# Larger ScalarE bursts at other slots, and one state product moved from GpSimd to VectorE, in a selective scan kernel

## The diff under test

Five tables and two bursts of ScalarE change. The gate's four blocks are made in one burst per sequence, at slot 4, 2, 2 and 4 of steps 0, 4, 8 and 12. The silu of the next sequence's u is made as two and two blocks, at slot 5 of the second and slot 4 of the third step of a sequence; it was three and one, both at slot 4. The softplus of step 12 moves from slot 0 to 2, and the statistics of steps 4, 8 and 12 from slot 3 to 5. GpSimd makes the C products of pairs 0 and 4 in steps 4 and 8 (they were 0 and 2), and in step 11 those of 0 and 2 (they were 0, 2 and 4).

```diff
@@ -57,12 +57,13 @@
 TENSOR_CONV = (5, 6, 7, 8, 9)
 SUM_ORDERS = {(0,): (1, 0, 2, 3, 4, 5, 6, 7), (0, 2): (1, 0, 3, 2, 4, 5, 6, 7), (0, 2, 4): (1, 0, 3, 2, 5, 4, 6, 7),
               (0, 4): (1, 0, 2, 3, 5, 4, 6, 7)}
-POOL_C = ((0, 4), (0,), (0, 2), (0, 2), (0, 2), (0, 2), (0, 2), (0, 2, 4), (0, 2), (0, 2, 4), (0, 2), (0, 2, 4), (0, 2),
+POOL_C = ((0, 4), (0,), (0, 2), (0, 2), (0, 4), (0, 2), (0, 2), (0, 2, 4), (0, 4), (0, 2, 4), (0, 2), (0, 2), (0, 2),
           (0, 2), (0, 2), (0, 2))
-SOFTPLUS_SLOTS = (2, 2, 2, 2, 0, 2, 2, 2, 0, 2, 2, 2, 0, 2, 2, 2)
-GATE_SLOTS = ((4, 6), (2, 5), (2, 5), (2, 5))
+SOFTPLUS_SLOTS = (2, 2, 2, 2, 0, 2, 2, 2, 0, 2, 2, 2, 2, 2, 2, 2)
+GATE_SLOTS = (4, 2, 2, 4)
+SILU_SLOTS = {1: 5, 2: 4}
 C_LAG = 3
-STATS_SLOTS = (5, 3, 5, 3, 3, 3, 3, 3, 3, 3, 3, 3, 3, 3, 3, 3)
+STATS_SLOTS = (5, 3, 5, 3, 5, 3, 3, 3, 5, 3, 3, 3, 5, 3, 3, 3)
 TENSOR_RESIDUAL = (0, 1, 2, 6, 8)
 FIRST_FILL = (6, 0, 2, 2, 3)
 IDLE_FILL = {(0, -1): 14, (0, 3): 3, (1, 3): 4, (3, 3): 4, (4, 1): 3, (5, 6): 2, (7, 6): 2, (8, 1): 2, (8, 6): 2, (9, 6): 2,
@@ -691,12 +692,12 @@
                     act.wait_ge(d_dtu, (b - 1) * KB)
                 act.activation(u[:, b % 2, first:last], acc[:, first:last], ACT.Silu).then_inc(u_done, last - first)
 
-            def gate_half(b, half):
+            def gate_batch(b):
 
                 act.wait_ge(g_nb, (b + 1) * KB)
-                if b > 0:
-                    act.wait_ge(gated, b * KB - 1 + half)
-                for k in range(half * (KB // 2), (half + 1) * (KB // 2)):
+                for k in range(KB):
+                    if b > 0 and k in (0, KB - 1):
+                        act.wait_ge(gated, b * KB - (1 if k == 0 else 0))
                     act.activation(gate[:, k, :], x1_block(b, k), ACT.Silu, bias=g_r[:, 2, k:k + 1],
                                    scale=g_r[:, 1, k:k + 1]).then_inc(g_done, 1)
 
@@ -839,13 +840,13 @@
                         minus_mean(g_mv, b + 1, k, g_scratch, g_mean)
                     if j == 3 and s - 1 in TENSOR_RESIDUAL:
                         x1_evac(s - 1)
-                    if k == 0 and j in GATE_SLOTS[b]:
+                    if k == 0 and j == GATE_SLOTS[b]:
                         act.preload_act_table_set("silu_and_others")
-                        gate_half(b, GATE_SLOTS[b].index(j))
+                        gate_batch(b)
                         act.preload_act_table_set("natural_log_exp_and_others")
-                    if j == 4 and k in (1, KB - 2) and b + 1 < BATCH:
+                    if j == SILU_SLOTS.get(k) and b + 1 < BATCH:
                         act.preload_act_table_set("silu_and_others")
-                        silu_blocks(b + 1, *((0, KB - 1) if k == 1 else (KB - 1, KB)))
+                        silu_blocks(b + 1, (k - 1) * (KB // 2), k * (KB // 2))
                         act.preload_act_table_set("natural_log_exp_and_others")
                     if j == STATS_SLOTS[s] and is_g:
                         var_sum(g_mv, b + 1, k, g_scratch, g_mean, s + 1, g_var)
```

## The computation

```python
x = silu(conv(in_proj(ctx)) + conv_b)
dt, B, C = split(x_proj @ x);  dt = softplus(dt_proj @ dt + dt_b)
for t in range(512):                       # per channel d and state n
    state = state * exp(dt[t] * A) + dt[t] * u[t] * B[t]
    y[t] = sum_n(state * C[t])
y = (y + D * x) * silu(layernorm(x_in))    # the gate
x = x_in + y
out = x + layernorm(x) @ sum(factors) / sqrt(8) + bias
```

## Baseline

| what | value |
| --- | --- |
| time, median of 3 runs | 481.11 us (479.55 to 481.75) |
| the profiled execution: its own time, its span | 481.48 us, 479.7 us |
| busy: PE, DVE, ACT, POOL | 438.1, 451.2, 363.0, 429.4 us |
| POOL's product with C, waiting for DVE's scan | 13.4 us in 7 waits |
| POOL's product with C, one | 2394 ns |
| DVE waiting for POOL's inputs | 0.5 us in 1 wait |
| chain of work that ended last | POOL 39%, DVE 18%, issue 18%, PE 15% |
| 15 loads of the softplus table and 15 back | 1283 ns each |

### Its profile

One profiled execution on the slowest core, in us unless ns is written; L12 is line 12 of the kernel. 1 busy time (PEld: TensorE's weight loads), 2 busy tenths in 40 slices (PEclk: granted clock), 3 DMA queues, 4 the chain that ended last, 5 costly groups with the idle time before them and its releaser, 6 DMA issues.

```text
span 479.7 us, 4156 instructions
## 1 busy us (share of the span) xinstructions
PE 438.1 (91%) x1119; PEld 187.4 (39%) x1132; DVE 451.2 (94%) x324; ACT 363.0 (76%) x595; POOL 429.4 (90%) x226
## 2 busy tenths in 40 slices
PE   8998798899999779899989798899989998989996
PEld 5242342434433243433434243343434443334432
DVE  5798899999999999999999997999998999999996
ACT  4678795887689798796899879697899876654422
POOL 4369999899999999997999979798999969999982
PEclk9999899999999969999999889999999999999999
DMA  5799746339992000100793000000495000000002
GB/s 193 260 350 359 198 81 142 51 78 217 292 362 77 1 0 0 53 15 0 239 412 122 0 23 0 1 23 0 118 396 237 1 22 23 22 22 22 2 0 88
DMA packets 16848, 53.97 MB, mean 113 GB/s; under 512 B 1828, under 2 KB 2084, under 8 KB 15800
## 3 DMA queue, kind: packets, MB, share of 16 engines
q1 hardware_dynamic: 15384, 45.14, 26.3%
q0 software_dynamic: 1152, 8.39, 8.7%
q10 hardware_dynamic: 288, 0.18, 0.1%
HBM read 49.24 MB, written 4.46 MB: 112 GB/s over the span
## 4 chain that ended last, share of the span: by engine, by line
POOL 39%; DVE 18%; issue 18%; PE 15%; DMA 5%; ACT 3%; SPq 2%; POOLq 0%; DVEq 0%
POOL h L1103 30%; DVE dA L956 12%; POOL h L1096 6%; PE y L528 6%; DMA b_rep<-bc_scratch 4%; DVE h L956 3%; DVE h L962 2%; PE work L406 2%; POOL dtu L1089 2%; PE work L516 1%; SPq L339 1%; ACT dA L786 1%; PE dA L432 1%; PE y L618 1%; SPq L334 1%
## 5 line engine op out<-in xcount | busy, mean ns | idle before, releaser
L1103 POOL TENSOR_TENSOR h<-b_rep,dtu 128x1024 f32<-128x1024 f32 x127 | 303.7, 2440 | 12.3 <-DMA b_rep<-bc_scratch 11.5
L528 PE MATMUL y<-h,ident 128*128 128x512 f32 x508 | 242.4, 615 | 30.9 <-DVE h L962 28.1
L956 DVE TENSOR_TENSOR_SCAN dA<-dA,h 128x1024 f32<-128x1024 f32 x94 | 214.9, 2287 | 13.8 <-ACT dA L786 13.3
L786 ACT ACTIVATE dA<-dt,a_neg 128x512 f32<-128x512 f32 x256 | 165.6, 680 | 76.2 <-DVE h L962 62.2
L528 PEld LDWEIGHTS y<-h,ident 128*128 128x128 f32 x508 | 94.6, 194 | 165.1 <-issue 107.2
L962 DVE TENSOR_TENSOR h<-dA,c_rep 128x1024 f32<-128x1024 f32 x93 | 113.4, 1219 | 2.1
L1096 POOL TENSOR_TENSOR h<-h,c_rep 128x1024 f32<-128x1024 f32 x34 | 81.4, 2394 | 13.5 <-DVE h L956 13.4
L956 DVE TENSOR_TENSOR_SCAN h<-dA,h 128x1024 f32<-128x1024 f32 x34 | 77.5, 2278 | 0.1
L516 PE MATMUL work<-fsum,xnT 128*128 128x512 f32 x64 | 28.8, 592 | 0.0
L406 PE MATMUL work<-ctx_sb,w_in 128*128 128x512 f32 x60 | 28.1, 598 | 0.3 <-DMA ctx_sb<-ctxT 0.3
L930 DVE SCALAR_TENSOR_TENSOR acc<-work,chan,acc 128x511 f32<-128x511 f32 (+2 forms) x30 | 21.6, 730 | 1.3 <-ACT acc L665 1.2
(11 more groups left out here) (130 smaller groups left out, 397.4 us busy)
## 6 DMA issues: line engine op xcount, KB each, us to landing
b_rep<-bc_scratch SPq DMA_DIRECT2D x32, 512.0 KB, 9.6
c_rep<-bc_scratch SPq DMA_DIRECT2D x32, 512.0 KB, 9.7
fsum<-factors POOLq DMA_DIRECT2D x8, 1024.0 KB, 8.1
x<-x SPq DMA_DIRECT2D x4, 1024.0 KB, 7.6
out<-x SPq DMA_DIRECT2D x16, 256.0 KB, 2.0
ctx_sb<-ctxT SPq DMA_DIRECT2D x3, 512.0 KB, 5.5
ctx_sb<-ctxT SPq DMA_DIRECT2D x2, 256.0 KB, 4.4
w_in<-w_inT SPq DMA_DIRECT2D x1, 384.0 KB, 5.2
```

Source lines behind the costliest of these rows:

```text
L528: mm = pe.matmul(y[:], ident[:], h[:, (s * PAIRS + j) % H_RING, i, :], start=False, stop=(j == sum_order(s)[-1] and i == 1))
L786: act.activation(dA[:, j % 2, i, :], dt[:, k % 2, :], ACT.Exp, scale=a_neg[:, k, 2 * j + i:2 * j + i + 1]).then_inc(exp_done, 1)
L956: dve.tensor_tensor_scan(pair if on_pool(s * PAIRS + j) else decay, decay, pair, 0.0, ALU.mult, ALU.add).then_inc(scanned, 1)
L1103: pool.tensor_tensor(h[:, (s * PAIRS + j) % H_RING], b_rep[:, j], dtu[:, k % 2, :].unsqueeze(1).to_broadcast([P, 2, L]), ALU.mult).then_in ...
```

## Expected

The prediction took VectorE to set the pace, with waits for ScalarE's decays. Its terms, -2.6 - 1.0 - 1.5 - 0.4 + 1.2 = -4.3 us, cut to about three quarters, -3.2, gave 477.9 us, range 475.2 to 481.2.

## Timing with the edit

The kernel needs nearly the same time, 0.47% less.

The changed kernel takes 479.01 us, the median of 16 runs (477.38 to 481.49), against 481.06 us (479.55 to 483.71): a ratio of 0.9953, 95% interval 0.9933 to 0.9972, so 2 us less and clear of noise. Its profiled execution took 479.65 us, with a span of 477.8 us.

The account below looks back on a forecast made before the run.

Parts of the forecast that it names:

- What bounds the kernel: Whole kernel: VectorE sets the pace, busy 451.2 of 479.7 us, waiting 0.5 us for GpSimd, 13.3 us at most for decays.
- taking a product off GpSimd: Step 11: one product moved to VectorE costs 1.2 us there, and GpSimd's relief of 2.39 us buys nothing.
- The gate in steps 4, 8 and 12: Whole burst covered behind pair 2 in steps 4 and 8, 1.5 us saved; softplus wait gone in step 12, 1.0 saved.
- The silu in step 9: Step 9: behind pair 5 a full scan and product cover the two-block burst; wait 3.16 to about 0.5 us, 2.6 saved.
- 0.4 more in step 1: Step 1: perhaps 0.4 us saved.
- the 4.3 us added up: Sum over the steps: -2.6 - 1.0 - 1.5 - 0.4 + 1.2 = -4.3 us.
- Taking three quarters of the sum: GpSimd is busy nearly all of steps 2 to 6 and 13 to 15, so -4.3 us was cut to -3.2.
- The strongest rival: Four whole gate bursts each cost VectorE some 1.5 us more; with step 11, 484.0 us; slower by over 0.5%: chance 0.08.

## Afterwards

### Why the prediction was right in direction and too large in size

The forecast was 477.9 us, 3.2 us less than before, with most of the chance on a gain of over 0.5%; measured were 479.01 us, 2.05 us less, a ratio of 0.9953. That lies just within 0.5%, an outcome that had been given a chance of 0.34, against 0.58 for a larger gain.

**The main cause.** The kernel became faster since the whole gate bursts, with the slots arranged around them, take away waits of VectorE for decays. With this part alone it took 478.33 us against 481.38, ratio 0.9913 (0.9877 to 0.9949). The part is a bundle of whole bursts, softplus slot, statistics slots and product pairs. That the whole bursts need the product pairs was shown, but the new softplus slot, or the new product pairs with half bursts and the old statistics slots, was never run by itself. The changed kernel gives a part of the gain back, 1.3 us, with the product that step 11 moved to VectorE: step 11 took 26.44 us with it and 25.16 without. With that product on GpSimd again the kernel took 477.52 us, 0.9902 of the time before (0.9866 to 0.9938) instead of 0.9953 (0.9933 to 0.9972).

**What bounds the kernel** was named rightly: VectorE. It waits 0.5 us for GpSimd in both kernels, each step whose waits for decays went became shorter by about as much, and taking a product off GpSimd made the kernel slower, as forecast (1.2 us said, 1.29 in the trace).

**The gate in steps 4, 8 and 12** was put at 0.5, 1.0 and 1.0 us; the steps are 0.48, 1.22 and 1.08 us shorter. That pair 2's product, on VectorE, covers the burst of steps 4 and 8 was shown by giving it back to GpSimd: the wait in front of pair 3 of step 4 rose from 0.18 to 1.29 us and that of step 8 from nothing to 0.90, and the two steps took 1.28 and 1.14 us more. Step 0 was left out of the sum: its two waits of 1.16 and 2.17 us became one of 2.57, which is 0.8 us. (A step is one of 16, numbered from 0; its length is the distance from VectorE's scan of pair 0 to the next such scan.)

**The silu in step 9** was the step that failed. The forecast said that behind pair 5, with two blocks of silu in the burst, a wait of about 0.5 us would be left of 3.16, so 2.6 saved, and 0.4 more in step 1. In the trace 0.34 us are left in front of pair 5 and 2.04 in front of pair 6. ScalarE's timeline in step 9 of the changed kernel shows what the estimate did not count:

```profile
285.67 1.29 ACT L787 ACTIVATE dA<-dt,a_neg 128x512 f32<-128x512 f32 x2
288.51 0.60 ACT L771 ACTIVATE xnT<-work 128x512 f32<-128x512 f32 x1 [1.55 <-issue]
289.00 1.30 ACT L787 ACTIVATE dA<-dt,a_neg 128x512 f32<-128x512 f32 x2
290.32 1.28 ACT L848 ACT_TABLE_LOAD   x1
291.61 1.06 ACT L693 ACTIVATE u<-acc 128x1024 f32<-128x1024 f32 x1
292.69 1.28 ACT L850 ACT_TABLE_LOAD   x1
293.98 0.63 ACT L705 ACTIVATE xn<-x 128x512 f32<-128x512 f32 x1
294.52 0.19 ACT L705 ACTIVATION_READ_ACCUMULATOR xn<-x 128x1 f32 x1
294.61 1.28 ACT L787 ACTIVATE dA<-dt,a_neg 128x512 f32<-128x512 f32 x2
```

The decays of pair 5 start only at 289.00: ScalarE first has to copy out TensorE's transposed block and stood 1.55 us for it. TensorE's and VectorE's rows show both ends of that:

```profile
287.82 0.60 PE L474 MATMUL work<-ident,xn 128*128 128x128 f32 x4
...
286.57 1.23 DVE L963 TENSOR_TENSOR h<-dA,c_rep 128x1024 f32<-128x1024 f32 x1
```

The transposed block was ready at 288.42 us, but the bank for the decays was free at 287.80, with the end of pair 3's product. So the copy cost the decays 1.2 us. While the burst stood behind pair 4 it had filled that time, and the same copy in the kernel before waited for nothing. And a mean, 0.6 us, stands between the burst and the next decays. The forecast had neither term, and together they are about the 1.9 us by which the waits left in step 9 exceed its 0.5. Two kernels that differ in the silu alone show 0.44 us gained in step 9 and 0.73 in step 1, and 1.2 us given back in steps 2, 5, 6 and 10, where a burst of two blocks or the later slot delays decays a little. The rest of step 9's 1.33 us, 0.88, came with the whole gates, without the silu. The silu's sum is zero, and the kernel with the silu change alone took 481.86 us against 481.38, ratio 1.0009 (0.9983 to 1.0036). So the 3.0 of the 4.3 us added up that stood for the silu were not there.

**Taking three quarters of the sum**, because GpSimd is nearly always busy, was a wrong reason: nothing was lost to GpSimd, whose own waits for VectorE grew from 13.4 to 15.4 us. The cut of 1.1 us and the missing 0.8 us of step 0 hid most of the silu's error of 3.0 us, so that the number came out as near as it did is luck.

**The strongest rival**, in which each of four whole gate bursts makes VectorE wait 1.5 us more, was added up wrongly: four times 1.5 and 1.2 us against the silu's 3.0 is 4.2 us more, which gives 485.3 us and not 484.0. It did not happen: the whole bursts shortened steps 4, 8 and 12.

**The table loads** cost on ScalarE what the rows say, 2 x 1.28 us for a burst, and eight of them fewer is its 10.3 us less of busy time. Only what they delay at a pair counts: the waits of step 0 and the lengths of steps 4, 8 and 12 together are 3.5 us less. The Trainium skill, "ScalarE: Activation LUTs", section "What ACT_TABLE_LOAD costs", gives about 1.38 us of drain beside each load's 1283 ns; here the trace does not agree, since in the rows above the silu starts 1.29 us after the load before it started, and the next work 1.29 us after the second.

**What stays open.** In the profiled execution of the changed kernel step 6 was 1.87 us longer than in a kernel with the same instructions up to there. The granted clock differs by execution, so the traces alone can't price it. Over all runs the median of a run's mean granted clock was 0.993 in the changed kernel, 0.989 with the whole gates alone, 0.979 with the silu alone and 0.985 before; that fewer waits of VectorE keep the clock up, and that this is part of the gain, was not tested. The traces fit it. In the kernel before, step 9 was 0.88 us longer than with the whole gates alone, behind a granted clock of 0.67 and 0.65 from 270 to 280 us. The three traces in which VectorE waited 0.90 us or more for decays in step 8 all have five-microsecond stretches at 0.62 to 0.70 at the end of step 8 and the start of step 9, and the four without such a wait have 1.00 there.

### What to carry to other kernels

Where an engine is late for the one that sets the pace, count everything that stands between its two deliveries, its own waits included: a burst moved to a later slot uncovers the wait that it had filled. Merging two bursts pays what the second delayed, not the loads it saved, and needs a place where the consumer has more to do; here one product moved to the right pair made that place. A moved operation off a busy engine is a cost wherever the receiving engine sets the pace.

### What the runs showed of the hardware

TensorE idled 2.34 us in front of a sum and its granted clock fell from full to 0.50; in a kernel with the same instructions up to there it idled 2.36 us and the clock stayed at 1.00. One fall made four matmuls take 3.78 us instead of 1.98, and step 6 took 1.87 us longer. The Trainium skill, "TensorE: Matmul & The Clock Gate", section "Part 1: The HAM clock gate (the "warmup" mystery)", says that the moment at which the clock rises varies from run to run. These two traces show the like for a fall in the middle of a kernel.
